# Attention scores of a whole graph in one burst, outputs two units later

### What does this kernel compute?

```
q = _split_heads(input_graph @ Wq + bq)
k = _split_heads(input_graph @ Wk + bk)
v = _split_heads(input_graph @ Wv + bv)
scores = jnp.einsum('bhqd,bhkd->bhqk', q, k) / jnp.sqrt(HD)
scores = scores + beta * adj_e
scores = jnp.where(adj_e > 0, scores, -9000000000000000.0)
probs = jax.nn.softmax(scores, axis=-1)
out = jnp.einsum('bhqk,bhkd->bhqd', probs, v)
h = jnp.maximum(_layernorm(x, axis=-1), 0.0)
x = x + _L3_gnn_ref(h, adj, ...)
```

### Which lines change?

Scores are made for a whole graph at a time: one burst of twelve in the even unit, where the four row tiles take turns, instead of six in each unit. The outputs of a set now come two units after its transposes, so every unit from the second on has six outputs between its six transposes. VectorE takes both sets of scores in the even unit, one before and one after the copy of probabilities, and finishes a graph in the odd unit. Fills are spread otherwise: M0 and M1 after units 0 and 1, M2 and M4 ahead of the transposes of units 2 and 4, M3 and M5 after them, and V0 to V3 after units 8, 10, 12 and 14 (before: 6, 8, 10 and 12). After the last unit twelve outputs remain instead of six.

```diff
--- before.py
+++ after.py
@@ -62,14 +62,15 @@
 
 FIRST_FILLS = [(0, what) for what in ("T0", "T1", "T2", "T3", "M0", "M1", "M2", "M3", "M4", "M5")]
 FILLS_BEFORE = [(n, f"{what}{g}") for g in range(GROUP) for n, what in ((0, "V"), (1, "T"))]
-FILLS_AFTER = {2 * k: [(1, f"M{2 * k}"), (1, f"M{2 * k + 1}")] for k in range(MIXES // 2)}
-FILLS_AFTER |= {MIXES + 2 * g: [(1, f"V{g}")] for g in range(GROUP)}
-OUTPUTS_IN = {2 * (n * GROUP + g) + 2: [(n, g, s) for s in range(SETS)] for n in range(HALVES) for g in range(GROUP)}
-
-OUTPUTS_IN |= {UNITS - 1 + s: [(HALVES - 1, GROUP - 1, s)] for s in range(SETS)}
+FILLS_AHEAD = {SETS * k: [(1, f"M{2 * k}")] for k in range(1, MIXES // 2)}
+FILLS_AFTER = {0: [(1, "M0")], 1: [(1, "M1")]} | {SETS * k: [(1, f"M{2 * k + 1}")] for k in range(1, MIXES // 2)}
+FILLS_AFTER |= {MIXES + 2 * (g + 1): [(1, f"V{g}")] for g in range(GROUP)}
+OUTPUTS_IN = {v + SETS: (v // SETS // GROUP, v // SETS % GROUP, v % SETS) for v in range(UNITS)}
 RING = FIRST_FILLS + FILLS_BEFORE
-for unit_nth in range(UNITS + 1):
-    RING += [(n, f"O{g}") for n, g, s in OUTPUTS_IN.get(unit_nth, []) if s == 0]
+for unit_nth in range(UNITS + SETS):
+    RING += FILLS_AHEAD.get(unit_nth, [])
+    if unit_nth in OUTPUTS_IN and unit_nth % SETS == 0:
+        RING.append((OUTPUTS_IN[unit_nth][0], f"O{OUTPUTS_IN[unit_nth][1]}"))
     RING += FILLS_AFTER.get(unit_nth, [])
 
 
@@ -550,10 +551,7 @@
                     for k in range(MIXES):
                         fill(0, f"M{k}")
                     fill(*FILLS_BEFORE[0])
-                    for v in range(SETS):
-                        begin_scores(v)
-                        for i in range(ROWS * TILES):
-                            head_score(v, i)
+                    head_scores(0)
                     for item in FILLS_BEFORE[1:]:
                         fill(*item)
 
@@ -583,21 +581,18 @@
                                        hT_group(t, c), start, stop)
                 last.then_inc(head_value_in_psum if what[0] == "V" else qk_in_psum, 1)
 
-            def begin_scores(v):
-                n, g, tiles = unit(v)
+            def head_scores(graph_nth):
+                n, g = graph_nth // GROUP, graph_nth % GROUP
                 pe.wait_ge(qk_ready, n * MIXES + MIXES)
-                if v >= SETS:
-
-                    pe.wait_ge(heads_ready, (v - SETS + 1) * TILES)
-
-            def head_score(v, i):
-                n, g, tiles = unit(v)
-                c, j = i // TILES, tiles[i % TILES]
-                rows = slice(j * HEAD, (j + 1) * HEAD)
-                last = pe.matmul(head_bank[j][:, c * NODES:(c + 1) * NODES], qkT[rows, n, 0, c, g, :],
-                                 qkT[rows, n, 1, c, g, :], start=True, stop=True)
-                if i == ROWS * TILES - 1:
-                    last.then_inc(heads_in_psum, 1)
+                if graph_nth:
+
+                    pe.wait_ge(heads_ready, graph_nth * ROW_TILES)
+                for c in range(ROWS):
+                    for j in range(ROW_TILES):
+                        rows = slice(j * HEAD, (j + 1) * HEAD)
+                        last = pe.matmul(head_bank[j][:, c * NODES:(c + 1) * NODES], qkT[rows, n, 0, c, g, :],
+                                         qkT[rows, n, 1, c, g, :], start=True, stop=True)
+                last.then_inc(heads_in_psum, 1)
 
             def transpose_prob(v, i):
                 n, g, tiles = unit(v)
@@ -630,28 +625,23 @@
             def attention():
                 of_unit = ROWS * TILES
                 for v in range(UNITS):
-                    if v + SETS < UNITS:
-                        begin_scores(v + SETS)
-                        for i in range(of_unit):
-                            head_score(v + SETS, i)
-                    outputs = OUTPUTS_IN.get(v, [])
-                    beside_transposes, after_transposes = outputs[:1], outputs[1:]
-                    for heads in beside_transposes:
+                    if v % SETS == 0 and v + SETS < UNITS:
+                        head_scores(v // SETS + 1)
+                    for item in FILLS_AHEAD.get(v, ()):
+                        fill(*item)
+                    heads = OUTPUTS_IN.get(v)
+                    if heads:
                         begin_outputs(*heads)
                     for i in range(of_unit):
                         transpose_prob(v, i)
-                        for heads in beside_transposes:
-                            output(*heads, i)
-                    for heads in after_transposes:
-                        begin_outputs(*heads)
-                        for i in range(of_unit):
+                        if heads:
                             output(*heads, i)
                     for item in FILLS_AFTER.get(v, ()):
                         fill(*item)
-                for heads in OUTPUTS_IN[UNITS]:
-                    begin_outputs(*heads)
+                for v in range(UNITS, UNITS + SETS):
+                    begin_outputs(*OUTPUTS_IN[v])
                     for i in range(of_unit):
-                        output(*heads, i)
+                        output(*OUTPUTS_IN[v], i)
 
 
             pe.wait_ge(built, 7)
@@ -833,6 +823,8 @@
                     take(*FILLS_BEFORE[2 * g + 1])
                     head_exponent(g // TILES, (g % TILES,))
                 for v in range(UNITS):
+                    for item in FILLS_AHEAD.get(v, ()):
+                        take(*item)
                     take_probsT(v)
                     if v + SETS < UNITS:
                         head_exponent(v + SETS)
@@ -1197,7 +1189,7 @@
 
             def take_head_scores(v):
                 n, g, tiles = unit(v)
-                wait_ahead(dve, waits_passed, (edge_bias_ready, 1), (heads_in_psum, v + 1))
+                wait_ahead(dve, waits_passed, (edge_bias_ready, 1), (heads_in_psum, v // SETS + 1))
                 for part, j in enumerate(tiles):
                     for c in range(ROWS):
                         last = dve.tensor_tensor_reduce(scores[:, g % 2, c * ROW_TILES + j, :],
@@ -1241,12 +1233,13 @@
                         take_head_scores(g)
                     take_hT_low(FIRST_A + 1, g)
                 for v in range(UNITS):
+                    if v % SETS == 0 and v + SETS < UNITS:
+                        take_head_scores(v + SETS)
                     take_probsT(v)
-                    if v + SETS < UNITS:
-                        take_head_scores(v + SETS)
-                    for n, g, s in OUTPUTS_IN.get(v, []):
-                        if s == SETS - 1:
-                            finish(n, g)
+                    if v % SETS == 0 and v + SETS < UNITS:
+                        take_head_scores(v + SETS + 1)
+                    if v % SETS and v in OUTPUTS_IN:
+                        finish(*OUTPUTS_IN[v][:2])
                 finish(1, GROUP - 1)
 
             def first_norm(pair):
```

### Where does the old version spend its time?

One profiled execution on the slowest core, in us unless ns is written; L12 is line 12 of the kernel. 1 busy time (PEld: TensorE's weight loads), 2 busy tenths in 40 slices (PEclk: granted clock), 3 DMA queues, 4 the chain that ended last, 5 costly groups with the idle time before them and its releaser, 6 DMA issues.

```text
span 392.4 us, 6618 instructions; the slowest of 8 cores (389.7 to 392.4 us)
## 1 busy us (share of the span) xinstructions
PE 378.2 (96%) x2264; PEld 334.7 (85%) x2264; DVE 303.7 (77%) x1006; ACT 168.0 (43%) x377; POOL 111.6 (28%) x195
## 2 busy tenths in 40 slices
PE   5999999999999999998999999999999999999995
PEld 4998898898898898995896897897896788888985
DVE  4669899889769688999576997986997855557772
ACT  3333443352450441343465214334234576666660
POOL 3200770851821963923801000000011350000000
PEclk9699999999999999999999999999999999999995
DMA  7999811001003001101000031000000000000101
GB/s 154 266 226 292 218 40 63 0 2 60 1 2 120 2 1 62 60 2 61 3 0 1 2 116 67 0 0 2 0 3 0 2 0 3 21 22 23 41 20 40
DMA packets 9616, 19.55 MB, mean 50 GB/s; under 512 B 1648, under 2 KB 6640, under 8 KB 9456
## 3 DMA queue, kind: packets, MB, share of 16 engines
q1 hardware_dynamic: 9584, 19.14, 17.2%
HBM read 17.57 MB, written 1.57 MB: 49 GB/s over the span
## 4 chain that ended last, share of the span: by engine, by line
PE 85%; DVE 7%; ACT 4%; DMA 1%; issue 1%; POOL 1%; SPq 0%; DVEq 0%
PE bank L115 20%; PE bank L116 19%; PE bank L117 19%; PE bank L625 5%; PE bank L610 4%; PE bank L412 4%; PE bank L411 4%; PE bank L597 3%; PE bank L345 3%; PE bank L383 2%; DMA raw_weights<-in_weights 1%; ACT h L683 1%; DVE hT L892 1%; PE bank L527 1%; ACT hT L688 1%
## 5 line engine op out<-in xcount | busy, mean ns | idle before, releaser
L115 PE MATMUL bank<-weights_high,hT 128*128 128x384 f32 x288 | 101.9, 354 | 4.1 <-DVE hT L892 2.5
L116 PE MATMUL bank<-weights_low,hT 128*128 128x384 f32 x288 | 97.4, 338 | 0.0
L117 PE MATMUL bank<-weights_high,hT 128*128 128x384 f32 x288 | 97.4, 338 | 0.0
L115 PEld LDWEIGHTS bank<-weights_high,hT 128*128 128x128 f32 x288 | 54.9, 191 | 5.9 <-DVE hT L892 2.8
L116 PEld LDWEIGHTS bank<-weights_low,hT 128*128 128x128 f32 x288 | 54.9, 191 | 0.9
L117 PEld LDWEIGHTS bank<-weights_high,hT 128*128 128x128 f32 x288 | 54.8, 190 | 0.0
L912 DVE TENSOR_TENSOR proj<-bank,directed_bias 128x384 f32<-128x384 f32 x72 | 38.9, 551 | 15.7 <-PE bank L117 15.7
L115 PE MATMUL bank<-hT,weights_high 128*128 128x512 f32 x108 | 42.9, 398 | 0.5 <-DVE hT L892 0.4
L116 PE MATMUL bank<-hT,weights_high 128*128 128x512 f32 x108 | 42.1, 390 | 0.0
L117 PE MATMUL bank<-hT,weights_low 128*128 128x512 f32 x108 | 42.1, 389 | 0.0
L825 ACT ACTIVATE scores<-scores,head_max 128x128 f32<-128x128 f32 x96 | 30.0, 390 | 12.0 <-DVE head_max L1210 12.0
(11 more groups left out here) (123 smaller groups left out, 780.2 us busy)
## 6 DMA issues: line engine op xcount, KB each, us to landing
raw_weights<-in_weights SPq DMA_DIRECT2D x17, 576.0 KB, 5.2
out<-features SPq DMA_DIRECT2D x8, 192.0 KB, 1.9
directed_bias<-in_directed_bias SPq DMA_DIRECT2D x1, 1152.0 KB, 17.1
features<-in_x SPq DMA_DIRECT2D x4, 192.0 KB, 3.7
features<-in_x SPq DMA_DIRECT2D x1, 768.0 KB, 11.8
raw_weights<-in_weights SPq DMA_DIRECT2D x3, 192.0 KB, 5.4
directed_bias<-in_directed_bias SPq DMA_DIRECT2D x3, 192.0 KB, 10.7
directed_gamma<-in_directed_gamma SPq DMA_DIRECT2D x1, 576.0 KB, 9.7
```

The lines of the kernel that those rows point to most:

```text
L115: pe.matmul(out, left[0], right[0], start=start, stop=False)
L116: pe.matmul(out, left[0], right[1], start=False, stop=False)
L117: return pe.matmul(out, left[1], right[0], start=False, stop=stop)
```

### How fast was the old version?

| what | value |
|---|---|
| device time, median of 3 runs | 394.07 us (393.37 to 395.55) |
| the profiled execution's own time | 394.08 us |
| its span, slowest core (all cores 389.7 to 392.4) | 392.4 us |
| TensorE busy | 378.2 us, 96% |
| VectorE busy | 303.7 us, 77% |
| ScalarE busy | 168.0 us, 43% |
| GpSimd busy | 111.6 us, 28% |
| chain that ended last | TensorE 85%, VectorE 7%, ScalarE 4% |
| scores, transposes, outputs on that chain (lines 597, 610, 625) | 3%, 4%, 5% |
| VectorE, one bank of probabilities copied (line 1215) | 0.56 us |
| VectorE, reciprocal and product of finish (lines 1222, 1224) | 0.22 and 0.56 us |
| granted clock of TensorE, 354.0 to 376.2 us | 1.00 |
| granted clock of TensorE, 376.2 to 392.4 us | 0.66 |

### What was predicted before the run?

TensorE was taken to bound the attention units. Savings of 0.9 us for each of six graphs and 0.5 for graph 0, 6 us, less 1.5 and 1 us of waits, tail even, left 3.5 us: 390.5 us, range 387 to 394.5.

### Faster or slower?

Change in run time: -0.98%.

The changed kernel took 390.22 us (median of 4 runs, 390.01 to 390.42) against 393.72 us for the kernel before beside it: a ratio of 0.9902, 95% interval 0.9874 to 0.9929. That is 3.5 us less.

The account below looks back on a forecast made before the run.

Parts of the forecast that it names:

- the size of that burst: Attention graphs: twelve scores together take 1.27 us against 1.74 for two bursts of six, saving about 0.5 us a graph.
- Outputs beside the transposes: Attention graphs: transposes and outputs cost about 3.4 us a graph instead of 3.8, 0.4 us less.
- Waits in the middle: About 1.5 us waited in graph 3, without a fill; ring waits of some 0.3 us per later graph, 1 us in all.
- the tail taken as even: After the last transposes: twelve lone outputs and their wait offset by unit 14, filled by V3 without lone outputs; no net change.
- The way to the other side: Units 5 to 8: low clock doubles some 5 us of work, tail outputs 2.7 us more; about 396.5 us; slower 0.12.

### Why was the prediction right in its total and wrong in some of its terms?

The forecast was 390.5 us, with a range of 387 to 394.5; measured were 390.22 us against 393.72 for the kernel before. The direction and the size came out, but three terms were badly sized, and that the total is so close is luck: their errors cancelled.

The words used here: attention is done in 16 units, two for each of graphs 0 to 7. The "middle" is the stretch from unit 0 to the start of unit 14, the "tail" what follows. V3 is the last projection of values, 1.75 us at full clock, which the change moved from the middle into unit 14. Outputs and "fills", projections put between the other work, go to a ring of two PSUM banks, so the outputs of one graph can have to wait until VectorE has finished the graph before (the reciprocal of its sums and a product). Figures of a trace are those of the slowest core.

**The main cause of the gain is the twelve-head burst on four row tiles.** With the scores and VectorE's order changed and all else as before, the kernel took 387.01 us (ratio 0.9812), its middle 49.99 us instead of 56.74, and a graph 6.37 us instead of 7.36. Of these 0.99 us the burst is 0.86: two bursts of six scores cost 0.87 us each, twelve scores in turns over four row tiles 0.88. When the twelve stood in the order of the sets, two row tiles first and then the other two, a burst cost 1.20. So joining the two bursts saves 0.54 us a graph and the turns 0.32. That kernel was at 0.9979 of the time of before, but there the clock also fell in the middle of two of the eight cores, which took 3.1 us more than the other six. The Trainium skill, in "TensorE: Matmul & The Clock Gate", section "The mechanism", says that loading the weights of one row group of the array overlaps with products on another. The trace agrees: 24 records in 0.95 us on four row tiles against 12 in 0.94 on two.

**The first step that failed is the size of that burst.** The forecast took 1.27 us for twelve scores from the only place before where twelve stood together, and called them "on all four row tiles". They were, but two at a time: six on tiles 0 and 1, then six on 2 and 3. It forecast 0.5 us saved per graph, 3.5 in all, and for that order this was a good figure (0.54). Measured, with only the scores changed: 0.99 us in a graph, 6.75 over the middle, and 0.32 more in the first burst.

**Outputs beside the transposes: also mis-sized.** The forecast had 0.4 us a graph, 2.4 in all. A graph without waits after the change takes 6.05 us (350.83 to 356.88), against 6.37 with the scores changed alone, so 0.32 us. But not every graph gives it: with its waits and V3 set aside, the changed kernel's middle has only 1.3 us less work than that of the kernel with the scores changed alone.

**Waits in the middle: close.** The forecast had 2.5 us: 1.5 us in graph 3, which lost its fill, and 1 us for outputs that wait for a finish. The trace has 0.36 us in graph 2, 0.40 and 0.70 in and right after graph 3, 0.41 and 0.40 in graphs 5 and 6: 2.3 us. They eat more than the gain of the outputs part.

**The second step that failed is the tail taken as even.** From the start of unit 14 to the last output the kernel before needed 10.55 us and the changed one 14.65, V3 of 1.75 us among it, so 2.35 us more. The forecast had named the pieces of the last wait, for a copy, a reciprocal and a product of 0.56 + 0.22 + 0.56 us (measured 1.28), and twelve outputs that stand alone, but set them off against the better filled unit 14. It had put the wait for a finish at 0.3 us for each later graph. Graphs 5 and 6 show why unit 14 is worse: there TensorE spends 0.88 us on the next burst of scores first and then waits 0.40; unit 14 has no burst left to make, and waits the whole 1.28.

The clock adds to it. It is at 1.00 up to unit 14. TensorE idles 1.28 us among light work, and from 372.4 us its records are those of the lower level, 1.2 GHz: the products of V3 take 0.52 us instead of 0.34. The clock is back at 375.8, seven products into V3; the next wait of 1.28 us begins at 378.05, and the twelve outputs take 5.30 us. In the kernel before, six of them took 2.74.

That the low clock in the tail comes with the waits was shown by two runs. With useless products in the two waits, the twelve outputs took 2.84 us and the kernel 387.39 us (ratio 0.9831). With the outputs of the last two graphs in PSUM banks of their own, so that the waits are gone and no work is added, it took 384.48 us (ratio 0.9749), and the tail 7.92 us instead of 14.65. On all eight cores of the first and on seven of the second the clock stayed at full speed to the end, but for 0.04 us on one; on the last core of the second it fell in the last 1.5 us, with no wait ahead, and cost 0.5 us. The tail put back in its old order, with the first wait left in, gave nothing (0.9931). And such a wait doesn't bring the clock down each time: on one of the eight cores of the changed kernel it stayed at full speed behind the same 1.28 us, and the tail took 10.66 us. The same page of the Trainium skill, in its section "HAM oscillation — how this bites in real kernels", tells of a kernel whose clock fell each time TensorE waited for DMA, and advises an order of work in which it stays busy. The run with useless products agrees, 387.39 us against 390.22, with waits for a PSUM bank in the place of DMA.

**The sum,** from the traces: the first burst 0.3 and the scores in the middle 6.75, less 1.0 for outputs and fills there (2.3 of waits, 1.3 of work saved), less 2.35 of tail: 3.7 us, against 3.5 measured and 4.0 between the two profiled spans. Forecast: 6 less 2.5 less 0, also 3.5. The part on outputs and fills as a whole cost 3.2 us (390.22 against 387.01).

**The way to the other side** named a low clock in the stretch around units 5 to 8. Its time, 396.5 us, is less than its own terms give: 390.5 with 5 and 2.7 more is 398.2. In the changed kernel that low clock did not come (1.00 up to 369.98 us), but it was near. With the twelve scores in the order of the sets it came on two of eight cores. With bursts of six and the later outputs, VectorE's finish behind the scores, TensorE waited 2 us in five graphs of six and the kernel took 421.04 us; with the finish ahead of them 405.58 us, the clock at half for 10 us around the graph without a fill.

What stays open: why the clock fell in that stretch and not in the changed kernel, whose waits there are of a like size (0.40 and 0.70 us), and why it stayed up on one core in the tail. No run separated the length of waits from the amount of work around them. That VectorE takes two sets in the even unit was not undone on its own in the changed kernel.

### What carries over to other kernels?

Small products that fill a quarter of the array's rows should stand together and take turns over all four row tiles: joining two bursts of six was worth 0.54 us of 1.74, the order inside a burst 0.32 us of 1.20. When two parts of a change are made together, time each: here one gave 6.9 us and the other took 3.2 back. Where a late stage has TensorE waiting for a ring bank, look for a bank that has come free by then: without the two waits of 1.28 us the kernel was 5.7 us faster, more than twice their length, as much of the work behind them had run at half clock. And look at more than the slowest core: the clock can fall on some cores and not on others in one execution.

### What did the runs show of the hardware that was not expected?

- Twelve score products of 32 x 128 by 128 on four row tiles in turn take what six on two take: 0.88 against 0.87 us. Six on two tiles and then six on the two others take 1.20.
- The outputs with only 33 columns take 2.84 us for twelve heads at full clock and 5.30 at the low one, 1.87 times as long, about what the products of 384 columns pay (0.52 us instead of 0.34 a record, the next one starting after 0.32 instead of 0.17).
- Two waits of 1.28 us cost 2.8 us more in the end than two stretches of 1.45 us filled with useless products, by the clock alone.
- The same wait of 1.28 us was followed by the low clock on seven cores and not on the eighth, in one execution: a tail of 14.5 to 14.65 us against 10.66.
- The profile put five waits down to "issue" that were ring waits on VectorE's product; reading when that product ended (371.16, TensorE on at 371.26) named them, and taking the ring away removed the two of the tail.
